# Graph attention on VectorE: one input of two operations read from PSUM, exponentials written twice by ScalarE

## The chip, the cores and the metric

The kernel runs on one core of a Trainium2 chip. The metric is the device time of one execution in microseconds (us). Engines are named as in the profile: PE (TensorE matmul), PEld (its weight load), DVE (VectorE), ACT (ScalarE), POOL (GpSimd), SP (SyncE). PSUM is the accumulator memory that TensorE writes and that DVE and ACT can read and write; SBUF is the large on-chip memory.

## The reference, cut to what matters

A two-layer graph network over 6250 nodes with 96 features and 106250 edges, sorted by destination. The change lies in the first layer, edge attention with 4 heads of 24 features:

```python
q = (embeds[rows] @ qW).reshape(e, HEADS, dh)
k = (embeds[cols] @ kW).reshape(e, HEADS, dh)
v = (embeds[cols] @ vW).reshape(e, HEADS, dh)
scores = jnp.clip(jnp.einsum('ehd,ehd->eh', q, k), -10.0, 10.0)
exp_s = jnp.exp(scores)
norms = jax.ops.segment_sum(exp_s, rows, num_segments=nvar)[rows]
w = exp_s / (norms + 1e-08)
res = jax.ops.segment_sum(w[:, :, None] * v, rows, num_segments=nvar).reshape(nvar, d)
return embeds + res
```

The second layer is a graph convolution (normalised sum of neighbours' rows by degree) with a skip branch and a mish.

## The kernel before

Nodes lie in 49 buckets of 128. The edge list is cut in 832 rows of 128 edges; a row that touches two buckets is worked on once for each, so there are 880 tiles, taken in 220 groups of four. A Python function called `attention` exists for PE, DVE and ACT; one call of it is one iteration of four groups (g = 0 to 3), and p = g % 2 picks the half of each double buffer. There are 55 iterations, most of them in hardware loops. No scheduler sets an order: each engine runs its rows as they are written, and semaphores tie the engines.

**Gathers.** POOL issues one indirect DMA for each of the 832 rows (line 485, `gathers_by_row0`): it fetches the keys and values of the row's 128 source nodes from `kv_table` in HBM into a ring of 64 places in `arena`, by indices that lie in SBUF (`partner`). SP (line 414) passes on the arrival of every fourth one ("quad"). POOL may be up to 16 quads ahead; in a ring turn it waits until a place has been copied out.

**One group.** ACT reads a register with the number of the last quad that the group needs (lines 649, 650), waits for it, and copies four ring rows to `got` (line 656). PE turns one-hot matrices (line 962) and multiplies them with Q, which gives every edge its query in `psB[p]` (line 977). DVE multiplies queries by keys (line 1482), compares bucket numbers with an iota to get one-hot rows of the degree count (`bkt_hot`, line 1491), sums the products per head (line 1499), clips the scores (line 1504) and makes the next one-hot matrices (lines 1470, 1465). ACT takes the exponential (line 670) into the last four columns of each edge's message `msg`. DVE multiplies the values by it, spread over the 24 features of each head (line 1518), into the other 96 columns. PE sums messages by destination (line 1006) into `psC[p]`, and DVE adds them to `sums` (line 1447), two groups later. PE also accumulates degrees in `psD` (line 997).

**Names.** `src_i`, `dst_i` in the profile are also the buffers of products and scores, and of messages. `psB0`, `psB1`, `psD` are PSUM banks of 512 float32 columns; `psB[p]` is used up to column 384 and `psD` up to column 50 in this stage. On ACT, after the last group's exponential come the register read and copies of the group after it, then two wide casts (lines 679, 688). Once per iteration, through most of the stage, ACT also counts edges below a bucket (line 699, a 128x832 activation). In the first 25 iterations DVE also adds the residual for two buckets right behind line 1518 (line 1530, two operations on SBUF). The last eight iterations hold other preparations for the second layer between them.

Of the kernel before, what the change touches and what calls it, by code (L numbers as in the profile page):

```python
# [19 lines left out]
ACT = mybir.ActivationFunctionType  # L20
# [5 lines left out]
P = 128  # L26
HEADS = 4
EPS = 1e-5
CLIP = 10.0
GRP = 4  # L30
# [29 lines left out]
def gnn_kernel(nc, x, src, dst, qW, kW, vW, W_gcn, b_gcn, W_lin, b_lin, out):  # L60
    N, D = x.shape
    E = src.shape[0]
    DH = D // HEADS
    MSG = D + HEADS
    NB = -(-N // P)
    NS = NB + 1
# [42 lines left out]
    with ctx:  # L109
# [3 lines left out]
        def ps(name):  # L113
            return ctx.enter_context(nc.psum_tensor(name, [P, 512], F32))

        def sem(name):
            return ctx.enter_context(nc.semaphore(name))
# [61 lines left out]
        iota_n = sb("iota_n", [P, P])  # L179
        iota_b = sb("iota_b", [P, P], BF16)  # L180
# [58 lines left out]
        psB = [ps("psB0"), ps("psB1")]  # L239
        turned_hot = [psA[n][:, 0:GRP * P // 2].bitcast(BF16) for n in range(2)]  # L240
        psC = [ps("psC0"), ps("psC1")]
        psD = ps("psD")
        psE = ps("psE")
        row_bank = [psE, psA[0], psA[1]]
        partner_bank = [psB[0], psB[1], psB[0]]
# [92 lines left out]
        s_red = sem("scores_summed")  # L338
        s_score = sem("scores_clipped")
        s_exp = sem("exponentials")  # L340
        s_msg = sem("messages_made")
        s_part = [sem("bucket_parts0"), sem("bucket_parts1")]
        s_y = sem("final_exp_in")
# [179 lines left out]
        def _(act):  # L523
            a = Chain(act, s_a)
# [135 lines left out]
            def attention(i, first, last=False):  # L660
                slots = load_slots(i * TPI + GRP, TPI)
                for g in range(GPI):
                    p = g % 2
                    G0 = i * GPI + g

                    act.wait_ge(s_score, G0 + 1)
                    if not (first and g < 2):

                        act.wait_ge(s_part[0], G0 - 1)
                    nc.scalar.activation(msg[:, p, :, D:MSG],  # L670
                                         score[:, p, :].rearrange("p (t h) -> p t h", h=HEADS),
                                         ACT.Exp).then_inc(s_exp, 1)
                    if not (last and g == GPI - 1):
                        lay_out(1 - p, G0 + 1, slots[g * GRP:(g + 1) * GRP], first and g == 0)

                    act.wait_ge(s_hotp, G0 + 3)

                    act.wait_ge(s_q, G0 + 1)
                    nc.scalar.copy(hotT[:, p, :], turned_hot[p]).then_inc(s_hotT, 1)  # L679
                    widen((g + 2) % 4, G0 + 2, first and g < 2)  # L680
# [162 lines left out]
        def _(pe):  # L843
# [137 lines left out]
            def attention(i, first):  # L981

                buckets = load_buckets(i * TPI + (LEAD + GRP), TPI)
                for g in range(GPI):
# [13 lines left out]
                                              start=False, stop=False, skip_group_check=True)  # L998
                    mm.then_inc(s_degmm, 1)
                    pe.wait_ge(s_msg, G0 + 1)  # L1000
                    pe.wait_ge(s_wide, G0 + 1)
                    if not (first and g < 2):

# [140 lines left out]
        def _(dve):  # L1144
# [264 lines left out]
                dve.wait_ge(s_flag, 1)  # L1409
            v = v0  # L1410

            nc.vector.memset(key_l[:, NT:NTP], float(2 * P))
            dve.wait_ge(s_act0, len(CHUNKS))

# [40 lines left out]
            def attention(i, first):  # L1455

                buckets = load_buckets(tile_b0, i * TPI, TPI)
                for g in range(GPI):
# [29 lines left out]
                    if not (first and g == 0):  # L1488
                        dve.wait_ge(s_degmm, G0)
                    columns = bkt_b[:, bass.ds(i * TPI + g * GRP, GRP)].rearrange("p (c a) -> p c a", a=1)  # L1490
                    nc.vector.tensor_tensor(
                        bkt_hot[:], iota_b[:, 0:NS].rearrange("p (a n) -> p a n", a=1).to_broadcast([P, GRP, NS]),
                        columns.to_broadcast([P, GRP, NS]), ALU.is_equal)
                    add(1)
                    dve.wait_ge(s_prod, G0 + 1)
                    if not (first and g < 2):

                        dve.wait_ge(s_exp, G0 - 1)
                    nc.vector.tensor_reduce(score[:, p, :], prod.rearrange("p t (h d) -> p (t h) d", d=DH),  # L1499
                                            AX.X, ALU.add).then_inc(s_red, 1)  # L1500
                    add(2)
# [12 lines left out]
                    for j in range(GRP):  # L1514
# [3 lines left out]
                    nc.vector.tensor_tensor(  # L1518
                        msg[:, p, :, 0:D].rearrange("p t (h d) -> p t h d", h=HEADS),
                        rows4[:, :, D:2 * D].rearrange("p t (h d) -> p t h d", h=HEADS),  # L1520
                        msg[:, p, :, D:MSG].rearrange("p t (h a) -> p t h a", a=1).to_broadcast([P, GRP, HEADS, DH]),
                        ALU.mult).then_inc(s_msg, 1)

            one_hots(0, 0, 0, 0)
# [172 lines left out]
```

## Time and profile before

| | |
|---|---|
| median of 3 runs | 2516.28 us (2513.39 to 2518.94) |
| the profiled execution | 2512.55 us, its span 2510.7 us |
| attention stage, first gather to last copy of a group | 266 us to 1364 us of the span |
| busy over the span | POOL 65%, DVE 64%, PE 59%, ACT 33% |
| mean granted TensorE clock | 0.595 |

The time of the profiled execution is its span and 1.9 us around it. Busy shares are averages over stages that have different limits, so they don't say what sets the time; the chain of waits and the rows by stage do. POOL's busy time holds only its gathers; the fixed pause between two gathers appears as idle time "issue". Until 266 us the kernel sorts the edge list and projects; after 1364 us come the layer norm, the second table and the second layer, whose own gathers (line 501) run at a fixed pace.

### The profile page before, as it was taken

The numbers are of one execution on the slowest core, as the hardware profiler recorded it, in microseconds if no ns is written. First come the engines' busy times: TensorE is split into PE (matmuls) and PEld (weight loads), VectorE is DVE, ScalarE is ACT, GpSimd is POOL, SyncE is SP. The second block draws the span as 40 slices with busy tenths as digits, with TensorE's granted clock in tenths as the row PEclk, the third lists the DMA queues.
The fourth block names the chain that finished last, engine by engine and source line by source line (L and its number), as shares of the span: only waits on it lengthen the run. The fifth ranks groups of instructions, "written<-read, shape, count | busy, mean of one in ns | idle before, by whom it ended". The sixth has DMA issues, their size and how long they took to land.

```text
span 2510.7 us, 44654 instructions
## 1 busy us (share of the span) xinstructions
PE 1469.4 (59%) x7701; PEld 1307.0 (52%) x7702; DVE 1612.5 (64%) x6538; ACT 828.2 (33%) x2576; POOL 1635.3 (65%) x1695
## 2 busy tenths in 40 slices
PE   0365677778777877878775545455555544444441
PEld 0133577777777777777665534444444433333331
DVE  9999777887787777787778544444444544343435
ACT  8742355555555555555443400000000000000003
POOL 0000677777777777777774277777777777777772
PEclk9966566666666576566676555555555555555555
DMA  2011322222222222222221111111111111111112
GB/s 57 8 40 46 94 75 75 75 76 76 75 75 77 77 75 77 77 76 76 78 76 47 51 40 39 39 39 39 39 39 39 39 39 39 40 39 39 39 39 52
DMA packets 91720, 140.59 MB, mean 56 GB/s; under 512 B 41200, under 2 KB 64112, under 8 KB 91664
## 3 DMA queue, kind: packets, MB, share of 16 engines
q0 software_dynamic: 67120, 124.14, 18.6%
q1 hardware_dynamic: 23552, 14.73, 2.0%
q10 hardware_dynamic: 992, 1.14, 0.1%
q14 instruction: 41, 0.34, 0.0%
q8 instruction: 15, 0.25, 0.0%
HBM read 128.85 MB, written 11.05 MB: 56 GB/s over the span
## 4 chain that ended last, share of the span: by engine, by line
POOL 47%; issue 25%; DVE 15%; ACT 4%; PE 3%; DMA 2%; ACTq 2%; DVEq 1%; POOLq 0%; SPq 0%
POOL arena L501 24%; POOL arena L485 22%; DVE arena L1210 4%; DVE arena L1211 4%; DVE sums L1447 2%; ACT arena L656 1%; DMA arena<-kv_table,partner 1%; DMA arena<-g_table,idx_ring 1%; PE psC L1120 1%; ACTq L650 1%; ACT src_i L699 1%; PE psC L1006 1%; ACTq L645 0%; PE psB L1079 0%; ACT arena L539 0%
## 5 line engine op out<-in xcount | busy, mean ns | idle before, releaser
L501 POOL DMA_INDIRECT arena<-g_table,idx_ring x832 | 790.2, 950 | 323.3 <-issue 250.7
L485 POOL DMA_INDIRECT arena<-kv_table,partner x832 | 823.7, 990 | 253.6 <-issue 248.5
L1120 PE MATMUL psC<-arena,hot 128*128 x1760 | 442.0, 433 | 445.2 <-SPq L428 328.7
L1447 DVE TENSOR_TENSOR sums<-sums,psC 128x100 f32 (+1 forms) x1760 | 441.5, 251 | 358.3 <-PE psC L1120 262.2
L1120 PEld LDWEIGHTS psC<-arena,hot 128*128 128x128 f32 x1760 | 391.6, 328 | 499.8 <-issue 499.8
L1006 PE MATMUL psC<-dst_i,hot 128*128 128x100 f32 x1760 | 375.2, 381 | 140.1 <-DVE dst_i L1518 138.8
L1006 PEld LDWEIGHTS psC<-dst_i,hot 128*128 128x128 f32 x1760 | 328.4, 279 | 164.3 <-issue 140.3
L977 PE MATMUL psB<-Q,hotT 128*128 x1768 | 381.3, 387 | 48.8 <-DVE src_i L1482 44.9
L977 PEld LDWEIGHTS psB<-Q,hotT 128*128 128x128 f32 x1768 | 350.3, 294 | 63.9 <-issue 63.0
L583 ACT COPY idx_ring<-pair 128x4 int32 (+1 forms) x208 | 39.9, 193 | 969.3 <-DMA arena<-g_table,idx_ring 969.3
L656 ACT COPY arena<-arena 128x192 f32 x880 | 244.1, 348 | 200.7 <-SPq L414 90.6
L1431 DVE TENSOR_SCALAR hot<-iota_n,key_l 128x128 f32<-128x128 f32 x880 | 201.9, 305 | 110.3 <-issue 110.2
L1482 DVE TENSOR_TENSOR src_i<-psB,arena 128x384 f32<-128x384 f32 x220 | 122.7, 558 | 205.8 <-ACT arena L656 171.5
L1470 DVE TENSOR_SCALAR low_hot<-iota_b,low_b 128x128 bf16<-128x128 bf16 x880 | 201.4, 265 | 0.0
L456 POOL DMA_INDIRECT rows<-list,tile_row_i x14 | 13.8, 988 | 254.3 <-DMA list<-arena 250.3
L1465 DVE TENSOR_SCALAR hot_b<-iota_b,key_l 128x128 bf16<-128x128 bf16 x880 | 171.0, 296 | 0.3
L670 ACT ACTIVATE dst_i<-src_i 128x16 f32<-128x16 f32 x220 | 47.4, 216 | 328.1 <-DVE src_i L1504 280.1
L688 ACT CAST hot<-hot_b 128x512 f32<-128x512 bf16 x222 | 136.9, 617 | 0.0
L1518 DVE TENSOR_TENSOR dst_i<-arena,dst_i 128x384 f32<-128x384 f32 x220 | 120.7, 549 | 13.4 <-ACT dst_i L670 13.4
L679 ACT CAST hotT<-psA 128x512 f32<-128x512 bf16 x220 | 126.5, 575 | 0.0
L962 PE MATMUL psA<-ident_b,hot_b 128*128 128x128 bf16 x888 | 125.0, 287 | 1.8 <-DVE hot_b L1431 1.8
L1499 DVE TENSOR_REDUCE src_i<-src_i 128x16 f32<-128x384 f32 x220 | 119.8, 544 | 0.0
(220 smaller groups left out, 1451.7 us busy)
## 6 DMA issues: line engine op xcount, KB each, us to landing
arena<-kv_table,partner POOLq DMA_INDIRECT x832
arena<-g_table,idx_ring POOLq DMA_INDIRECT x832, 2.4
kv_table<-hot SPq DMA_DIRECT2D x10, 480.0 KB, 2.9
g_table<-arena SPq DMA_DIRECT2D x10, 240.0 KB, 2.3
out_x<-arena SPq DMA_DIRECT2D x4, 480.0 KB
list<-pair ACTq DMA_DIRECT2D x1, 832.0 KB, 3.4
rows<-list SPq DMA_DIRECT2D x1, 768.0 KB, 4.9
list<-arena SPq DMA_DIRECT2D x2, 208.0 KB
```

The lines of the kernel that those rows point to most:

```text
L485: nc.gpsimd.indirect_dma_start(out=kv_ring[:, n % RING, :], out_offset=None, in_=table, in_offset=bass.IndirectOffsetOnAxis(ap=partner[:, ...
L501: nc.gpsimd.indirect_dma_start(out=ring[:, n, :], out_offset=None, in_=table, in_offset=bass.IndirectOffsetOnAxis(ap=idx_ring[:, n % TPI:n ...
L656: ins = nc.scalar.copy(got[:, p * GRP + j, :], kv_ring[:, bass.ds(slots[j], 1), :].rearrange("p a w -> p (a w)"))
L679: nc.scalar.copy(hotT[:, p, :], turned_hot[p]).then_inc(s_hotT, 1)
L688: nc.scalar.copy(hot[:, place, :, :], hot_b[:, place, :, :]).then_inc(s_wide, 1)
L977: mm = nc.tensor.matmul(psB[p][:, j * D:(j + 1) * D], hotT[:, p, j * P:(j + 1) * P], Q[:, bass.ds(b, 1), :].rearrange("p a d -> p (a d)"), ...
L1006: mm = nc.tensor.matmul(psC[p][:, j * MSG:(j + 1) * MSG], hot[:, g, j, :], msg[:, p, j, :], start=True, stop=True)
L1120: mm = nc.tensor.matmul(psC[p][:, j * D:(j + 1) * D], hot[:, g, j, :], row, start=True, stop=True)
L1431: ins = nc.vector.tensor_scalar((hot if k else hot_b)[:, g, j, :], (iota_n if k else iota_b)[:], key_l[:, bass.ds(i * TPI + (off * GRP + j ...
L1447: nc.vector.tensor_tensor(at, at, psC[p][:, j * width:(j + 1) * width], ALU.add).then_inc(s_add[k], 1)
L1465: return nc.vector.tensor_scalar(hot_b[:, ahead, j, :], iota_b[:], key_l[:, bass.ds(i * TPI + ((g + 3) * GRP + j), 1)], None, ALU.is_equal)
L1470: return nc.vector.tensor_scalar(low_hot[:, j, :], iota_b[:], low_b[:, bass.ds(i * TPI + (g * GRP + j), 1)], None, ALU.is_equal)
```

## The change

The exponentials get a second home in PSUM, behind the queries in the same bank (`exps[p]`, columns 384 to 400 of `psB[p]`). ACT runs the exponential twice for a group: first to `exps[p]`, then to the message's columns as before. The value product on DVE reads `exps[p]` instead of the SBUF copy. The copy in SBUF stays for PE's sum, which waits for its own new semaphore. The comparison of bucket numbers reads a float32 iota from 50 free columns of `psD` instead of the bfloat16 iota in SBUF; that iota is copied there once, before the stage.

```diff
+        exps = [psB[n][:, GRP * D:GRP * D + GRP * HEADS] for n in range(2)]
         psD = ps("psD")
+        iota_ps = psD[:, P:P + NS]
...
+        s_weight = sem("exponentials_as_columns")
...
                         act.wait_ge(s_part[0], G0 - 1)
+                    nc.scalar.activation(exps[p], score[:, p, :], ACT.Exp).then_inc(s_exp, 1)
                     nc.scalar.activation(msg[:, p, :, D:MSG],
                                          score[:, p, :].rearrange("p (t h) -> p t h", h=HEADS),
-                                         ACT.Exp).then_inc(s_exp, 1)
+                                         ACT.Exp).then_inc(s_weight, 1)
...
                     pe.wait_ge(s_msg, G0 + 1)
+                    pe.wait_ge(s_weight, G0 + 1)
...
+            v.link(nc.vector.tensor_copy(iota_ps, iota_n[:, 0:NS]))
...
                     nc.vector.tensor_tensor(
-                        bkt_hot[:], iota_b[:, 0:NS].rearrange("p (a n) -> p a n", a=1).to_broadcast([P, GRP, NS]),
+                        bkt_hot[:], iota_ps.rearrange("p (a n) -> p a n", a=1).to_broadcast([P, GRP, NS]),
                         columns.to_broadcast([P, GRP, NS]), ALU.is_equal)
...
-                        dve.wait_ge(s_exp, G0 - 1)
+                        dve.wait_ge(s_weight, G0 - 1)
...
-                        msg[:, p, :, D:MSG].rearrange("p t (h a) -> p t h a", a=1).to_broadcast([P, GRP, HEADS, DH]),
+                        exps[p].rearrange("p (t h a) -> p t h a", h=HEADS, a=1).to_broadcast([P, GRP, HEADS, DH]),
                         ALU.mult).then_inc(s_msg, 1)
```

On ACT, one group of a late iteration reads in the program before as follows (the exponential, then the register read and copies of the next group, then the cast of the turned one-hot matrices):

```order
L670 ACTIVATE dst_i<-src_i 128x4x4 [waits bucket_parts0,scores_clipped]
L650 TENSOR_LOAD tables
L650 ISA x2
L651 REGISTER_ALU
L656 ISA [waits messages_made,row_quads0_arrived]
L656 COPY arena<-arena 128x192
```

The same place in the changed program, where its lines stand three to four further down:

```order
L673 ACTIVATE psB1<-src_i 128x16 [waits bucket_parts0,scores_clipped]
L674 ACTIVATE dst_i<-src_i 128x4x4
L653 TENSOR_LOAD tables
L653 ISA x2
L654 REGISTER_ALU
L659 ISA [waits messages_made,row_quads0_arrived]
L659 COPY arena<-arena 128x192
```

One activation without a wait of its own has moved in between the exponential and the register read.

On DVE, the first rows of an iteration before, from the product of queries and keys to the sum per head (`psC` holds the messages' sums, `bkt_hot` the bucket comparison):

```order
L1482 TENSOR_TENSOR src_i<-psB0,arena 128x384 [waits tiles_laid_out,queries_of_edges]
L1485 REGISTER_ALU
L1446 ISA [waits bucket_parts0]
L1447 ISA [waits tiles_added0]
L1447 TENSOR_TENSOR sums<-sums,psC0 128x100
L1491 ISA [waits degree_products]
L1491 TENSOR_TENSOR bkt_hot<-iota_b,bkt_b 128x200
```

And in the changed program:

```order
L1488 TENSOR_TENSOR src_i<-psB0,arena 128x384 [waits tiles_laid_out,queries_of_edges]
L1491 REGISTER_ALU
L1452 ISA [waits bucket_parts0]
L1453 ISA [waits tiles_added0]
L1453 TENSOR_TENSOR sums<-sums,psC0 128x100
L1497 ISA [waits degree_products]
L1497 TENSOR_TENSOR bkt_hot<-psD,bkt_b 128x200
```

No row has moved there; the comparison's first input is now `psD`.

## Rows read from the trace of the kernel before

**Rows 1.** The page: the chain that ended last, by engine and by line.
```profile
POOL 47%; issue 25%; DVE 15%; ACT 4%; PE 3%; DMA 2%; ACTq 2%; DVEq 1%; POOLq 0%; SPq 0%
```
**Rows 2.** Line 485 alone: duration ns min/median/max; its engine's idle time (us, times).
```profile
L485 POOL DMA_INDIRECT arena<-kv_table,partner x832: 945/949/1604, 265.9 to 1342.0; - x167
...
  issue: 248.5, 815
```
**Rows 3.** Groups by line, 266 to 1343: count, busy us, mean ns, idle before.
```profile
L485 POOL DMA_INDIRECT arena<-kv_table,partner x832 | 823.7, 990 | 253.6 <-issue 248.5 <-ACT arena L656 3.4 <-DMA arena<-kv_table,partner 1.8
...
L1447 DVE TENSOR_TENSOR sums<-sums,psC 128x100 f32 x852 | 211.5, 248 | 0.1
...
L1482 DVE TENSOR_TENSOR src_i<-psB,arena 128x384 f32<-128x384 f32 x215 | 119.9, 558 | 203.4 <-ACT arena L656 170.7 <-issue 32.5
L1518 DVE TENSOR_TENSOR dst_i<-arena,dst_i 128x384 f32<-128x384 f32 x215 | 118.0, 549 | 13.4 <-ACT dst_i L670 13.4
...
L1491 DVE TENSOR_TENSOR bkt_hot<-iota_b,bkt_b 128x200 bf16<-128x200 bf16 x215 | 77.3, 360 | 0.0
```
**Rows 4.** Timeline, 819 to 832: start, duration us, engine, line.
```profile
819.69 0.55 DVE L1518 TENSOR_TENSOR dst_i<-arena,dst_i 128x384 f32<-128x384 f32 x1
...
819.81 1.25 POOL L485 DMA_INDIRECT arena<-kv_table,partner  x1 [0.30 <-issue]
...
821.20 0.36 DVE L1491 TENSOR_TENSOR bkt_hot<-iota_b,bkt_b 128x200 bf16<-128x200 bf16 x1
821.37 1.01 POOL L485 DMA_INDIRECT arena<-kv_table,partner  x1 [0.30 <-issue]
...
830.63 0.56 DVE L1482 TENSOR_TENSOR src_i<-psB,arena 128x384 f32<-128x384 f32 x1 [1.08 <-ACT arena L656]
830.67 0.95 POOL L485 DMA_INDIRECT arena<-kv_table,partner  x1 [0.30 <-issue]
```
**Rows 5.** Timeline around 708: a gather that starts just ahead of line 1530.
```profile
708.12 1.28 POOL L485 DMA_INDIRECT arena<-kv_table,partner  x1 [0.30 <-issue]
708.16 0.42 DVE L1530 TENSOR_TENSOR X<-X,H  x2
```
**Rows 6.** Gathers by line in two stretches, 266 to 765 and 765 to 1232.
```profile
L485 POOL DMA_INDIRECT arena<-kv_table,partner x385 | 382.2, 993 | 117.4 <-issue 114.0 <-ACT arena L656 2.4 <-DMA arena<-kv_table,partner 0.9
...
L485 POOL DMA_INDIRECT arena<-kv_table,partner x363 | 357.6, 985 | 110.7 <-issue 109.5 <-ACT arena L656 0.6 <-DMA arena<-kv_table,partner 0.6
```
**Rows 7.** The chain of work in order of time: last copy of five groups.
```profile
715.07 0.35 ACT arena L656
...
719.20 0.35 ACT arena L656
...
723.56 0.35 ACT arena L656
...
727.70 0.35 ACT arena L656
...
733.63 0.35 ACT arena L656
```
**Rows 8.** Timeline of ACT, two groups of the last iterations.
```profile
1250.83 0.22 ACT L670 ACTIVATE dst_i<-src_i 128x16 f32<-128x16 f32 x1 [1.18 <-DVE src_i L1504]
1251.68 1.11 ACT L656 COPY arena<-arena 128x192 f32 x4 [0.63 <-issue]
...
1254.96 0.22 ACT L670 ACTIVATE dst_i<-src_i 128x16 f32<-128x16 f32 x1 [1.18 <-DVE src_i L1504]
1255.80 1.11 ACT L656 COPY arena<-arena 128x192 f32 x4 [0.62 <-SPq L414]
```
**Rows 9.** Timeline of DVE at the same place.
```profile
1252.01 0.55 DVE L1518 TENSOR_TENSOR dst_i<-arena,dst_i 128x384 f32<-128x384 f32 x1
1252.89 0.56 DVE L1482 TENSOR_TENSOR src_i<-psB,arena 128x384 f32<-128x384 f32 x1 [0.33 <-ACT arena L656]
```
**Rows 10.** The last gather in the chain, and the stage's end, from the chain.
```profile
1232.53 2.60 DMA arena<-kv_table,partner
...
1364.47 0.61 ACT arena L656 x2
```

## The prediction

> **What bounds the kernel now.** I read the chain of waits first: half of it is POOL and a quarter is "issue" [rows 1]. Then line 485 alone: 832 gathers, and in front of nearly each one the same pause of 0.30 us (248.5 us over 815) which is a wait for nothing [rows 2]. So from 266 us on POOL never waits for anyone: its 823.7 us of gathers and 253.6 us of pauses [rows 3] fill the 1077 us until the last one. A gather costs 0.990 + 0.305 = 1.295 us, a quad of four 5.18 us. The reader should distrust one thing here: the chain sometimes steps from POOL to ACT, though the pause before that gather is the usual 0.30.
>
> The group loop (ACT copies, DVE multiplies, sums and clips, ACT takes the exponential, reads a register, copies for the next group) waits for arrivals. How near is it to being the bound itself? In a stretch where the chain runs through it and not through the gathers, its groups' last copies start at 715.07, 719.20, 723.56, 727.70, 733.63 [rows 7]: 18.56 us for four groups (the last, longer step holds the count of line 699). 208 quads feed 220 groups, so the gathers allow 4 x 5.18 x 208/220 = 19.58 us for four groups. The loop has a margin of only 1.0 us in 19.6.
>
> That lasts until the last landing in the chain, at 1232.53 + 2.60 us. By then (1232 - 266)/5.18 = 187 quads are through, which serve about 196 groups (one group in 18 needs no new quad). From there to the last copies at 1364 [rows 10] the loop itself, with the preparations for layer two between, sets the time, some 24 groups. After it nothing touches the change.
>
> **Why a gather can get shorter.** A gather takes 945 ns at least and 949 in the median, but 990 in the mean [rows 2, 3]. The timeline shows who stretches it: the one that starts at 819.81, just behind the value product (line 1518, 819.69), takes 1.25; the one under the bucket comparison of line 1491 takes 1.01; the one under the product of line 1482, which is as long but has one input in PSUM, takes 0.95 [rows 4]. Both slow cases have two SBUF inputs; the change gives both a PSUM input. The third operation with two SBUF inputs, the residual of line 1530, stretches one to 1.28 [rows 5] and stays as it is.
>
> Here a rule has to be weighed. The Trainium skill, SBUF — State Buffer, section Who interferes with whom, says in effect that a two-input operation with both inputs in SBUF holds up GpSimd's reads, but explains why such a tensor_tensor was not seen to stall DMA: descriptor generation needs the write side. By that explanation these gathers would not be stretched at all and the first term below would be nought; by the rows here it is not.
>
> **Part 1, the gathers.** From 765 to 1232, where line 1530 no longer runs, 363 gathers take 357.6 us; at the median they would take 363 x 0.949 = 344.5, so 13.1 us are stretch that lines 1518 and 1491 cause. From 266 to 765, 385 take 382.2 [rows 6] against 365.4, so 16.8; of these I leave to line 1530 its 25 pairs, each able to hold one gather by 1.28 - 0.95 = 0.33: 8.3 us. That leaves 8.5. Together **-21.6 us** on the path until 1232. Bounds: nothing, if a read of PSUM holds POOL as well (the nearest row, line 1482, speaks against it), and 13.1 + 16.8 = 29.9, if line 1530 costs nothing. I take 21.6. What is left of the stretch after 1232 saves nothing, since there the loop is the bound.
>
> **Part 2, the second exponential.** ACT gets one more activation in each group, between the exponential and the register read. It is on the loop: the copies of the next group come behind it. The exponential takes 0.22 us, and the copies begin 0.63 us after its end, the time of register read and waits [rows 8]. The engine has room in those 0.63 us; what counts is whether the register read starts later. Bounds: 0 if the read only waits its turn at the sequencer and that costs nothing, 0.22 us for each group if it waits until the second exponential is done. A step of copies (four in 1.11 us) shows that activations follow one another faster than their length, which speaks for less than the upper end. I take 0.06.
>
> **Part 3, DVE's two operations.** Is a read from PSUM slower? Line 1482 (384 elements, one input in PSUM) takes 558, line 1518 (384, both in SBUF) 549: 9 ns. Is a fast bfloat16 mode lost in line 1491? From 100 elements at 248 ns (line 1447) and 384 at 558 one gets 353 ns for 200; line 1491 takes 360 [rows 3], so it runs at the float32 rate already. I add 0.01 us a group for line 1491, which is in the loop; bounds -0.01 and +0.10 (the broadcast over 24 features and 4 tiles, which no row shows from PSUM). Line 1518 has cover: behind it DVE idles 0.33 us until the copies are there [rows 9]; without that cover its 9 ns would count. A sentence apart: the Trainium skill, VectorE: DVE Perf Modes, section The TRN2 errata, gives 120 cycles of fixed cost with a PSUM source against 58 from SBUF, at 0.96 GHz an estimate of 65 ns more; by that line 1491 would add 0.065 to each group and the 24 groups at the end would cost 1.5 us more. The 9 ns measured here decide.
>
> In total the loop grows by **0.07 us** a group. In the last 24 groups this is on the path: **+1.7 us**. Before, it eats margin: the gathers will bring four groups in 19.58 - 21.6/187 x 4 x 208/220 = 19.14 us, the loop takes 18.56 + 0.28 = 18.84. It stays under, but with 0.3 us instead of 1.0, and whenever a group needs no new quad, the loop starts some 5 us behind and takes longer to catch up. What is late at 1232 when it is not caught up cannot be read; between 0 and one quad (5 us), I take **+3 us**.
>
> **Part 4, small things.** The iota is copied once in front of the stage, at most 0.3 us: **+0.3**. DVE's wait before line 1499 changes its semaphore; what it waits for is two groups old. PE gets a third wait before line 1006; the second exponential starts with the value product and is much shorter (0.22 against 0.55), so it is never the last. Queued behind that wait are PE's sums and next queries. PE's own clock alternates with its load in this stage; I cost that at nothing, as the stretch of [rows 7] holds it already.
>
> **Sum.** -21.6 + 3 + 1.7 + 0.3 = -16.6 us. The profiled execution, 2512.55, would be 2496.0; the median of the runs lies 3.7 above it, so 2516.28 - 16.6 = **2499.7 us**.
>
> **The rivals.**
> (A) Forecast, gain of 10 to 20 us: 0.62.
> (B) The loop becomes the bound, and it ends slower. It decides at a growth of (19.14 - 18.56)/4 = 0.145 us a group. That the register read waits for the second exponential (0.22) and line 1491 grows by 0.08 makes 0.30: four groups then take 19.76, 0.18 more than today's 19.58, which over 196 groups is +9, and the last 24 add 24 x 0.30 = 7. With the 0.3 of the copy that is 2532 us. For: the margin is thin. Against: the engine is free for 0.63 us there. 0.07.
> (C) In between, growth of 0.15 to 0.25: at 0.22, four groups take 19.44, so 49 x 0.14 = -7, the end +5: 2515 us. Gains of 0 to 10 us: 0.12.
> (D) The change doesn't do what it could: a gather is held by a two-input operation whatever memory it reads, through its length or its output. Then only +1.7 + 0.3 are left, and up to 3: 2518 to 2521 us. Against it stands the gather under line 1482. 0.09.
> (E) More than forecast: the loop is never late at the hand-over and line 1530 costs some 3 us less, -24.6 + 2 = -22.6: 2493.7 us, at most -28. 0.10.
>
> **How the numbers follow.** A measurement of this kernel can tell about 0.2% (5 us) from no change. Faster by more than that: A, E and half of C: 0.78. Within: the rest of C, most of D: 0.13. Slower: B and a rest of D: 0.09. The range holds A, E to near its end, C, and stops short of D and B: 2490 to 2516.
>
> **What would show each step.** The mean of line 485 falls from 990 ns to about 965, with the count still 832 and the pause still 0.30, and gathers that start under the value product take 0.95. The new first exponential and the second stand 0.12 to 0.22 apart; between the first's end and the first copy there were 0.63 us, now about 0.69. The bucket comparison takes 360 to 370 ns. The last copy comes 15 to 17 us sooner than 1364. After it all distances are as before. The prediction is wrong if the pauses of POOL grow, if a gather under the PSUM-reading product is stretched, or if ACT's copies no longer wait for arrivals in the middle of the stage and the time there doesn't fall.

## The result, and the profile after

The changed kernel takes 2482.37 us (median of four runs, 2479.94 to 2484.08) against 2515.76 of the kernel before (four runs, too): ratio 0.9869, 95% interval 0.9853 to 0.9886. It is 33 us faster; forecast were 16.6, and the range ended at 2490. The two profiled executions, 2512.55 and 2483.21 us, differ by 29.3, and so do their spans (2510.7 and 2481.4). The account below is made against these two; that the medians differ by more has to do with the first of them, which was shorter than each of the four runs beside it (2513.39 at least).

The page of the changed kernel, its chain by engine and its two kinds of gathers (lines stand three to six further down: 488 was 485, 659 was 656, 673 is the new exponential and 674 the old, 1524 was 1518, 1497 was 1491):

```profile
POOL 48%; issue 25%; DVE 14%; PE 4%; ACT 4%; DMA 2%; ACTq 1%; DVEq 1%; POOLq 0%; SPq 0%
...
L504 POOL DMA_INDIRECT arena<-g_table,idx_ring x832 | 788.2, 947 | 331.2 <-issue 251.7
L488 POOL DMA_INDIRECT arena<-kv_table,partner x832 | 788.4, 948 | 253.5 <-issue 249.8
```

It answers to [rows 1] and [rows 3]. POOL's share is as it was, but its 832 gathers of the attention stage take 788.4 us instead of 823.7, and their pauses 253.5 as before: 35.3 us went, and all of them from the gathers themselves. Their mean, 948 ns, is now that of the second layer's gathers (947). The gathers alone, min/median/max:

```profile
L488 POOL DMA_INDIRECT arena<-kv_table,partner x832: 942/946/1218, 266.4 to 1306.9; - x167
```

Against [rows 2] the median has hardly moved; the tail has gone: 7 gathers took more than 1.0 us, where there were 149. The one of 1.22 us starts at 1231.4, beside a preparation for the second layer. The value product still lies over the start of a gather, as it did in [rows 4], but the gather no longer takes notice:

```profile
1216.32 0.54 DVE L1524 TENSOR_TENSOR dst_i<-arena,psB 128x384 f32<-128x384 f32 x1
1216.39 0.95 POOL L488 DMA_INDIRECT arena<-kv_table,partner  x1 [0.30 <-issue]
```

0.95 us, where one 0.12 us behind the product's start took 1.25. The gathers in the two stretches of [rows 6], 266 to 765 and 765 to 1202 us:

```profile
L488 POOL DMA_INDIRECT arena<-kv_table,partner x399 | 378.2, 948 | 121.6 <-issue 119.7 <-ACT arena L659 0.9 <-DMA arena<-kv_table,partner 0.9
...
L488 POOL DMA_INDIRECT arena<-kv_table,partner x350 | 331.2, 946 | 106.6 <-issue 105.7 <-DMA arena<-kv_table,partner 0.6 <-ACT arena L659 0.3
```

748 gathers took 382.2 + 357.6 = 739.8 us before; these 749 take 709.4. For equal numbers that is 31.4 us less by the time of the hand-over, the moment at which the gathers stop being the bound and the group loop takes over. The groups of operations on DVE and ACT in the stage:

```profile
L1524 DVE TENSOR_TENSOR dst_i<-arena,psB 128x384 f32<-128x384 f32 x220 | 119.8, 545 | 6.5 <-ACT psB L673 6.3
...
L1497 DVE TENSOR_TENSOR bkt_hot<-psD,bkt_b 128x200 bf16<-128x200 f32 x220 | 78.9, 359 | 0.0
...
L674 ACT ACTIVATE dst_i<-src_i 128x16 f32<-128x16 f32 x220 | 43.7, 199 | 0.0
L673 ACT ACTIVATE psB<-src_i 128x16 f32<-128x16 f32 x220 | 41.2, 187 | 325.9 <-DVE src_i L1510 292.5
```

Neither DVE operation got slower from PSUM (549 to 545 ns, 360 to 359). The exponential to PSUM takes 187 ns, the one to SBUF behind it 199. The loop on ACT, to be held against [rows 8]:

```profile
1219.40 0.19 ACT L673 ACTIVATE psB<-src_i 128x16 f32<-128x16 f32 x1 [1.18 <-DVE src_i L1510]
1219.52 0.20 ACT L674 ACTIVATE dst_i<-src_i 128x16 f32<-128x16 f32 x1
1220.24 1.11 ACT L659 COPY arena<-arena 128x192 f32 x4 [0.52 <-issue]
```

From the start of the first exponential to the first copy there are 0.84 us, as there were 0.85 before. The second activation cost the loop nothing there. Last, the hand-over and the end of the stage, from the chain:

```profile
1196.38 2.60 DMA arena<-kv_table,partner
...
1334.86 0.61 ACT arena L659 x2
```

The last landing in the chain comes 36 us sooner than in [rows 10] (it is that of a quad one earlier, which is 5 of them) and the last copies 29.6 us sooner. From there to the end of the span nothing changed.

### The profile page after: what moved, and what is told of

It reads as the page before. It is cut to its first block, busy times and chain, and to the rows that moved or that the text cites. A ratio compares the mean times of both kernels' runs of the same rounds, so it can differ in the third digit from the quotient of the medians.

```text
span 2481.4 us, 44909 instructions
## 1 busy us (share of the span) xinstructions
PE 1444.2 (58%) x7701; PEld 1278.5 (52%) x7702; DVE 1611.8 (65%) x6539; ACT 852.1 (34%) x2796; POOL 1597.7 (64%) x1695
## 4 chain that ended last, share of the span: by engine, by line
POOL 48%; issue 25%; DVE 14%; PE 4%; ACT 4%; DMA 2%; ACTq 1%; DVEq 1%; POOLq 0%; SPq 0%
POOL arena L504 24%; POOL arena L488 23%; DVE arena L1215 4%; DVE arena L1216 4%; DVE sums L1453 1%; DMA arena<-g_table,idx_ring 1%; PE psC L1125 1%; ACT arena L659 1%; DMA arena<-kv_table,partner 1%; PE psC L1011 1%; PE psB L1084 1%; ACT arena L542 0%; PE psB L981 0%; ACTq L653 0%; ACT src_i L703 0%
## 5 line engine op out<-in xcount | busy, mean ns | idle before, releaser
L488 POOL DMA_INDIRECT arena<-kv_table,partner x832 | 788.4, 948 | 253.5 <-issue 249.8
L1011 PE MATMUL psC<-dst_i,hot 128*128 128x100 f32 x1760 | 364.1, 372 | 127.1 <-DVE dst_i L1524 126.6
L981 PE MATMUL psB<-Q,hotT 128*128 x1768 | 367.2, 376 | 53.1 <-DVE src_i L1488 47.4
L1011 PEld LDWEIGHTS psC<-dst_i,hot 128*128 128x128 f32 x1760 | 318.8, 272 | 149.6 <-issue 124.9
L981 PEld LDWEIGHTS psB<-Q,hotT 128*128 128x128 f32 x1768 | 336.8, 283 | 70.8 <-issue 69.9
L1476 DVE TENSOR_SCALAR low_hot<-iota_b,low_b 128x128 bf16<-128x128 bf16 x880 | 206.5, 269 | 0.0
L673 ACT ACTIVATE psB<-src_i 128x16 f32<-128x16 f32 x220 | 41.2, 187 | 325.9 <-DVE src_i L1510 292.5
L1524 DVE TENSOR_TENSOR dst_i<-arena,psB 128x384 f32<-128x384 f32 x220 | 119.8, 545 | 6.5 <-ACT psB L673 6.3
L1505 DVE TENSOR_REDUCE src_i<-src_i 128x16 f32<-128x384 f32 x220 | 119.9, 545 | 0.0
```

What stands on the lines that cost most here:

```text
L488: nc.gpsimd.indirect_dma_start(out=kv_ring[:, n % RING, :], out_offset=None, in_=table, in_offset=bass.IndirectOffsetOnAxis(ap=partner[:, ...
L981: mm = nc.tensor.matmul(psB[p][:, j * D:(j + 1) * D], hotT[:, p, j * P:(j + 1) * P], Q[:, bass.ds(b, 1), :].rearrange("p a d -> p (a d)"), ...
L1011: mm = nc.tensor.matmul(psC[p][:, j * MSG:(j + 1) * MSG], hot[:, g, j, :], msg[:, p, j, :], start=True, stop=True)
L1476: return nc.vector.tensor_scalar(low_hot[:, j, :], iota_b[:], low_b[:, bass.ds(i * TPI + (g * GRP + j), 1)], None, ALU.is_equal)
```

## The experiments

The theory after the result: **a gather is held when, at or just behind its start, VectorE runs an operation with two SBUF inputs, and until shortly before that operation ends; an unbroken row of such operations holds it through.** The rivals: that the residual goes on costing its 8 us whatever stands ahead of it (the prediction), that it is the amount of work on VectorE, that the second exponential or the PSUM reads cost or bring something of their own, and that much of the time had been the loop's.

The table shares out what the 832 gathers of a profiled execution took above 946 ns each, in us, counted gather by gather from the timelines. Where the product held a gather and the residual behind it held on, the part up to 0.12 us before the product's end is put down to the product. In brackets: gathers. What is left in each row are small amounts of a few ns and a few gathers under other operations.

| run | product | residual, behind it | residual alone | comparison |
|---|---|---|---|---|
| before | 21.2 | 8.4 (25) | 0 | 3.7 (35) |
| changed kernel | 0 | 0 | 0.2 (2) | 0 |
| `e1_exps_only` | 0 | 0 | 0.4 (5) | 4.0 (32) |
| `e2_iota_only` | 29.6 | 8.0 (24) | 0.2 (1) | 0 |
| `e3_second_exp_only` | 25.4 | 8.4 (25) | 0 | 4.8 (43) |
| `e4_residual_moved` | 30.9 | 0 | 0.1 (2) | 7.4 (63) |
| `e8_waste_from_psum` | 0 | 0 | 1.3 (6) | 0 |

### Each half alone, and the second exponential alone

Run `e1_exps_only`: only the value product reads PSUM (edit against the changed kernel, which also loses the copy of the iota).

```diff
-                        bkt_hot[:], iota_ps.rearrange("p (a n) -> p a n", a=1).to_broadcast([P, GRP, NS]),
+                        bkt_hot[:], iota_b[:, 0:NS].rearrange("p (a n) -> p a n", a=1).to_broadcast([P, GRP, NS]),
```

> The value product reads the exponentials from PSUM and ACT writes them twice; the bucket comparison reads SBUF as before. Theory (a gather is held only when it starts under an operation with two SBUF inputs, until the unbroken row of such operations ends): the stretch by the value product goes, with all that the residual adds behind it, and only the 3 to 4 us under the bucket comparison stay: mean gather 952 ns, none over 1.15 us, time about 2486 us. Rival (the residual holds gathers by itself, as the prediction priced it): 8 us of stretch stay with the residual, mean 962 ns or more, gathers of 1.28 us remain, time about 2493 us.

Measured: 2488.37 us, before 2517.43; ratio 0.9890 (0.9873 to 0.9906). The gathers:

```profile
L488 POOL DMA_INDIRECT arena<-kv_table,partner x832: 942/949/1367, 266.4 to 1314.1; - x167
```

From the first to the last start they take 1047.7 us, 7.2 more than in the changed kernel, a mean of 956 ns: 4 above what was expected and 6 under the 962 or more of the rival. The time, too, lies between the two. The table decides: the comparison stretches by 4.0 us, and the residual, still there with both inputs in SBUF, by 0.4 and not by 8. It isn't without effect: five gathers started under it, and the longest of them took 1.10 us. (The one of 1.37 us, over the limit of 1.15 that the expectation set, starts at 1239 beside a preparation for the second layer.) Of the gain of 33 us, 29 are the value product's.

Run `e2_iota_only`: only the bucket comparison reads PSUM.

```diff
+            v.link(nc.vector.tensor_copy(iota_ps, iota_n[:, 0:NS]))
...
-                        bkt_hot[:], iota_b[:, 0:NS].rearrange("p (a n) -> p a n", a=1).to_broadcast([P, GRP, NS]),
+                        bkt_hot[:], iota_ps.rearrange("p (a n) -> p a n", a=1).to_broadcast([P, GRP, NS]),
```

> Only the bucket comparison reads its iota from PSUM; one exponential, value product from SBUF. Theory: the stretch of 3 to 4 us under the bucket comparison goes, that under the value product stays: mean gather 985 ns, time 2511 to 2514 us. Rival (the comparison gets slower by 0.065 us from a PSUM source): comparison 420 ns instead of 360, time no better than before, 2516 to 2518 us.

Measured: 2514.37 us, ratio 0.9987 (0.9978 to 0.9997), 3 us. The time fits to 0.4 us; the reading of the gathers doesn't, though it comes from an execution of 2518.5 us, the slowest of the ten:

```profile
L486 POOL DMA_INDIRECT arena<-kv_table,partner x832 | 825.9, 993 | 253.5 <-issue 248.9 <-ACT arena L657 2.7 <-DMA arena<-kv_table,partner 1.8
...
L486 POOL DMA_INDIRECT arena<-kv_table,partner x832: 942/946/1772, 266.6 to 1344.7; - x167
```

The mean is 993, not 985, and one gather took 1.77 us. The stretch under the comparison had gone (it takes 359 ns, so the rival of 420 is out), but the value product and what follows it held about as many gathers as before (109 against 113), and each for longer: 29.6 us in place of 21.2 under the product alone. Here the expectation missed: how much is stretched also depends on where in the row the gathers start.

Run `e3_second_exp_only`: both exponentials written, PSUM read by nobody (edit against the changed kernel; the comparison reads SBUF again).

```diff
                     nc.scalar.activation(exps[p], score[:, p, :], ACT.Exp).then_inc(s_exp, 1)
...
+                    dve.wait_ge(s_weight, G0 + 1)
...
-                        exps[p].rearrange("p (t h a) -> p t h a", h=HEADS, a=1).to_broadcast([P, GRP, HEADS, DH]),
+                        msg[:, p, :, D:MSG].rearrange("p t (h a) -> p t h a", a=1).to_broadcast([P, GRP, HEADS, DH]),
```

> ACT writes the exponentials to PSUM and to SBUF, but DVE reads both inputs of both operations from SBUF as before; the PSUM copy is read by nobody. Theory (the second exponential runs beside the register read and costs the loop nothing): time and steps of the loop as before, 4.13 us between copies, 2515 to 2518 us, and the mean gather stays 990 ns. Rival 1 (prediction, 0.06 us a group on the path at the end and a later hand-over): 2518 to 2521 us. Rival 2 (the register read waits for it, 0.2 us a group): 2525 us or more. Here the value product waits for the second exponential, which under no theory is late.

Measured: 2519.19 us, ratio 1.0007 (0.9997 to 1.0016). ACT in the last iterations:

```profile
1299.38 0.19 ACT L673 ACTIVATE psB<-src_i 128x16 f32<-128x16 f32 x1 [1.41 <-DVE src_i L1509]
1299.51 0.20 ACT L674 ACTIVATE dst_i<-src_i 128x16 f32<-128x16 f32 x1
1300.24 1.11 ACT L659 COPY arena<-arena 128x192 f32 x4 [0.53 <-issue]
```

0.86 us from exponential to copy: the second one costs 0.01 us in the loop or nothing. The usual step between copies behind the hand-over, 4.14 us, is that of the kernel before. The median lies in the range of the prediction (2518 to 2521) and not in the theory's (2515 to 2518), but it is only 1.8 us above that of the kernel before beside it (2517.43), and its interval takes in no change. What it excludes is the case in which the register read waits (2525 or more). The expected mean gather of 990 ns was missed: it is 996, in one of the slower executions (2521.71), with not one operation of VectorE changed but its wait.

### The residual by itself

Run `e4_residual_moved`: the kernel before, its residual moved to where no other operation with two SBUF inputs is near.

```diff
+                    if rest and g in (1, 2):
+                        residual(i * 2 - 3 + g)
                     add(2)
...
-                attention(i, False)
-                residual(i * 2 - 2)
-                residual(i * 2 - 1)
+                attention(i, False, True)
```

> The kernel before, with the two residual operations of an iteration moved from right behind the value product to behind the sum per head of the second and third group, where their neighbours have one SBUF input at most. Theory: the residual holds a gather for long only as the continuation of the value product, so gathers of 1.59 us and 1.28 to 1.32 us go, at most 1.26 us stays; the mean falls from 990 to about 982 ns, time 2509 to 2513 us. Rival (it holds gathers by itself wherever it stands, 0.33 us each): the mean stays at 990 ns and gathers of 1.28 us start under the residual, time 2515 us.

Measured: 2521.96 us, ratio 1.0019 (1.0010 to 1.0029): slower by 4, and both expectations missed on the time. The longest gather is now 1432 ns (1604 before; the theory had 1.26 us at most), and what the residual does alone can be read from single gathers:

```profile
L485 POOL DMA_INDIRECT arena<-kv_table,partner x832: 942/949/1432, 266.6 to 1347.5; - x167
```

```profile
307.78 0.25 DVE L1532 TENSOR_TENSOR X<-X,H  x1
307.84 1.01 POOL L485 DMA_INDIRECT arena<-kv_table,partner  x1 [0.31 <-issue]
...
500.90 0.25 DVE L1532 TENSOR_TENSOR X<-X,H  x1
501.04 0.95 POOL L485 DMA_INDIRECT arena<-kv_table,partner  x1 [0.30 <-issue]
```

The first starts 0.19 us before the residual operation ends and is 0.06 late; the second starts 0.11 us before the end and is not late. So the residual does hold gathers by itself. The clearest case stands in a run described below, `e8_waste_from_psum`, in which the product (line 1534 there) reads PSUM and can't be what holds:

```profile
655.29 0.55 DVE L1534 TENSOR_TENSOR dst_i<-arena,psB 128x384 f32<-128x384 f32 x1
655.75 1.25 POOL L490 DMA_INDIRECT arena<-kv_table,partner  x1 [0.30 <-issue]
655.75 0.42 DVE L1546 TENSOR_TENSOR X<-X,H  x2
```

1.25 us, and the pair starts with the gather. In the changed kernel a gather that starts 0.05 us ahead of the pair, under a product that reads PSUM, is not held:

```profile
654.77 0.95 POOL L488 DMA_INDIRECT arena<-kv_table,partner  x1 [0.30 <-issue]
654.82 0.41 DVE L1536 TENSOR_TENSOR X<-X,H  x2
```

What the residual costs therefore depends on how many gathers start under it. In the kernel before, the product caught one in each of the 25 iterations and the pair held on, 8.4 us in all; alone the pair meets few (2 in the changed kernel, 6 in `e8_waste_from_psum`).

Moving it away still brought nothing: from the first to the last start the gathers take 1080.9 us against 1076.1. The 8.4 us behind the product went, but the product itself now held for 30.9 us in place of 21.2 and the comparison for 7.4 in place of 3.7. The stage fell into another alignment.

### The dose: the same throwaway operation from SBUF and from PSUM

Runs `e7_waste_from_sbuf` and `e8_waste_from_psum`: the changed kernel with one more product ahead of the value product, whose result nobody uses. The two differ in the memory of one input, and in nothing else.

```diff
+                    dve.wait_ge(s_weight, G0 + 1)
+                    if not (first and g == 0):
+                        dve.wait_ge(s_waste, G0)
+                    nc.vector.tensor_tensor(
+                        waste.rearrange("p t (h d) -> p t h d", h=HEADS),
+                        rows4[:, 0:2, D:2 * D].rearrange("p t (h d) -> p t h d", h=HEADS),
+                        msg[:, p, 0:2, D:MSG].rearrange("p t (h a) -> p t h a", a=1).to_broadcast([P, 2, HEADS, DH]),
+                        ALU.mult).then_inc(s_waste, 1)
```

(in the twin, `exps[p][:, 0:2 * HEADS]` in place of `msg`).

> The changed kernel with a throwaway product in each group, ahead of the value product: 192 elements, both inputs in SBUF, about 0.35 us, its result used by nobody. Theory (a gather that starts from 0.05 us before to 0.1 us ahead of the end of an operation with two SBUF inputs waits for its end): gathers of 1.0 to 1.18 us come back where they start under it, the mean rises from 948 to 951 to 960 ns, and the value product behind it, with its PSUM input, adds nothing to that. Rival (what slows the gathers is the amount of work on VectorE at that place): as much stretch here as in the twin run with the PSUM input. Time 2486 to 2496 us, as the loop grows too.

> The twin: the same throwaway product, its second input from the PSUM copy of the exponentials. Theory: no gather is stretched by it, mean 948 ns; the time is 2482 us plus what 0.26 us more on VectorE does to the loop, and 2 to 8 us under the SBUF twin. Rival (amount of work): mean and time as in the twin.

Measured against 2516.51 before: 2492.63 us, ratio 0.9907 (0.9890 to 0.9923), and 2486.59 us, ratio 0.9878 (0.9860 to 0.9897). The gathers as groups, SBUF first:

```profile
L490 POOL DMA_INDIRECT arena<-kv_table,partner x832 | 797.0, 958 | 253.5 <-issue 247.4 <-ACT arena L661 4.3 <-DMA arena<-kv_table,partner 1.8
```

```profile
L490 POOL DMA_INDIRECT arena<-kv_table,partner x832 | 791.8, 952 | 253.6 <-issue 249.7 <-ACT arena L661 2.1 <-DMA arena<-kv_table,partner 1.8
```

And one meeting in each, a gather that starts 0.04 us before the throwaway product. From SBUF:

```profile
519.32 1.21 POOL L490 DMA_INDIRECT arena<-kv_table,partner  x1 [0.30 <-issue]
519.36 0.34 DVE L1529 TENSOR_TENSOR waste<-arena,dst_i 128x192 f32<-128x192 f32 x1
519.63 0.54 DVE L1534 TENSOR_TENSOR dst_i<-arena,psB 128x384 f32<-128x384 f32 x1
```

From PSUM:

```profile
518.86 0.95 POOL L490 DMA_INDIRECT arena<-kv_table,partner  x1 [0.30 <-issue]
518.90 0.34 DVE L1529 TENSOR_TENSOR waste<-arena,psB 128x192 f32<-128x192 f32 x1
519.16 0.54 DVE L1534 TENSOR_TENSOR dst_i<-arena,psB 128x384 f32<-128x384 f32 x1
```

1.21 against 0.95 us, with all else alike. That shows the cause: the second SBUF input, and neither the length of the operation nor the work on VectorE. The value product that follows in the same row, with its PSUM input, lets the gather go. The difference of the medians is 6 us, and the slowest run from PSUM (2488.84) is faster than the fastest from SBUF (2490.04); the gathers' sums differ by 5.2. Counted as in the table, the product from SBUF holds 36 gathers, for 7.7 us, and that from PSUM none. The twin's mean of 952 ns missed the expected 948 by a little, and it is 4 us slower than the changed kernel, 3.4 of them in the gathers (791.8 against 788.4). Of these 1.1 are the residual's, which met six gathers here; most of the rest is a median of 949 in place of 946 ns, which nothing here explains.

### Where the two rhythms meet

Run `e9_product_ahead`: the kernel before, with the value product ahead of the four operations on `hot_b`.

```diff
-                    if not (first and g == 0):
-
-                        dve.wait_ge(s_hotp, G0)
-                        dve.wait_ge(s_wide, G0)
-                    for j in range(GRP):
-                        ins = one_hot(j)
-                    ins.then_inc(s_hot[0], 1)
                     dve.wait_ge(s_exp, G0 + 1)
                     nc.vector.tensor_tensor(
...
                         ALU.mult).then_inc(s_msg, 1)
+                    if not (first and g == 0):
+
+                        dve.wait_ge(s_hotp, G0)
+                        dve.wait_ge(s_wide, G0)
+                    for j in range(GRP):
+                        ins = one_hot(j)
+                    ins.then_inc(s_hot[0], 1)
```

> The kernel before, all in SBUF and one exponential, with the value product put ahead of the four one-hot operations on hot_b, so some 0.65 us earlier in its group. Theory with lock (a group that waits for its gathers always starts 0.13 us after their arrival, so the value product always falls on the same place of the next gather's start, 0.1 us before it, the worst one; moved by 0.65 us it falls between two starts): the stretch falls to half or less, mean gather 950 to 970 ns, time 2490 to 2505 us. Rival (where the two meet is chance): mean 985 to 995 ns and 2513 to 2518 us.

Measured: 2504.91 us, ratio 0.9956 (0.9940 to 0.9973). The median is at the edge of the expected range, but the profile speaks for the rival: mean 986 ns.

```profile
L485 POOL DMA_INDIRECT arena<-kv_table,partner x832 | 820.0, 986 | 253.6 <-issue 246.6 <-ACT arena L656 5.2 <-DMA arena<-kv_table,partner 1.8
```

The profiled execution took 2514.63 us and the three others 2504.35 to 2505.20, so the profile doesn't show what the median has. That the alignment matters is supported; that it is locked to one place is not, and it stays open.

### The loop behind the gathers

Runs `e5_register_early` (on the changed kernel) and `e6_before_register_early` (on the kernel before): ACT reads the register with the next group's last quad before it waits for the scores.

```diff
+                    if not (last and g == GPI - 1):
+                        quad = quad_of(G0 + 1)
                     act.wait_ge(s_score, G0 + 1)
...
-                        lay_out(1 - p, G0 + 1, slots[g * GRP:(g + 1) * GRP], first and g == 0)
+                        lay_out(1 - p, G0 + 1, slots[g * GRP:(g + 1) * GRP], first and g == 0, quad)
```

> The changed kernel with ACT's register read (number of the last quad that the next group needs) ahead of the wait for the scores instead of behind the two exponentials. Theory (from the last landing in the chain on, and in catching up, the loop of copies, product, sum, clip, exponential, register read sets the time): the step between copies falls from 4.13 by 0.3 us or so where the loop is the bound, about 30 groups at the end bring 5 to 10 us, time 2473 to 2478 us. Rival (PE at its lower clock or VectorE is the bound right behind it, 3.9 us a group): gain under 3 us.

> The kernel before, all in SBUF, with only ACT's register read put ahead of the wait for the scores. Theory (gathers bound it to 1235 us, the loop from there): the gathers are as stretched as before or nearly so, mean 980 to 1000 ns; the gain is that of the end alone, 8 to 11 us as on the changed kernel, time 2505 to 2509 us. Rival (most of the time between 266 and 1235 us was the loop's, not the gathers'): 15 us or more.

Measured on the changed kernel: 2473.25 us, ratio 0.9827 (0.9811 to 0.9844), 9 us under the changed kernel's 2482.37. ACT now goes straight from the exponentials to the copies:

```profile
1299.97 0.19 ACT L678 ACTIVATE psB<-src_i 128x16 f32<-128x16 f32 x1 [1.30 <-DVE src_i L1515]
1300.10 0.20 ACT L679 ACTIVATE dst_i<-src_i 128x16 f32<-128x16 f32 x1
1300.20 1.11 ACT L662 COPY arena<-arena 128x192 f32 x4
```

0.23 us in place of 0.84. The time is the expected one, and so is the place: behind the hand-over the usual step between copies falls from 4.13 to 3.75 us, and from the copies of group 197 of 220, the first behind the hand-over, to the last ones the stage takes 119.9 us in place of 130.2.

Measured on the kernel before: 2494.34 us, ratio 0.9912 (0.9896 to 0.9929). That is 22.6 us under 2516.93, in the rival's range and not in the theory's. ACT goes from its one exponential to the copies in 0.22 us:

```profile
1259.80 0.22 ACT L675 ACTIVATE dst_i<-src_i 128x16 f32<-128x16 f32 x1 [1.31 <-DVE src_i L1509]
1260.02 1.11 ACT L659 COPY arena<-arena 128x192 f32 x4
```

With two exponentials it was 0.23, so the second is as good as free without the register read behind it, too. The gathers say where the rest is from:

```profile
L485 POOL DMA_INDIRECT arena<-kv_table,partner x832 | 810.4, 974 | 253.4 <-issue 247.9 <-ACT arena L659 3.4 <-DMA arena<-kv_table,partner 1.8
```

Their sum fell by 13.3 us (823.7 to 810.4), and their mean of 974 ns missed the 980 or more that was expected. Only what falls before the hand-over shortens the path: the 748th gather starts 9.7 us sooner (1232.5 to 1222.8), and so do the copies of group 197 (1235.3 to 1225.6). The last group's copies start 18.0 us sooner (1364.0 to 1346.0). So of the 19.3 us between the two profiled spans (2510.7 and 2491.4) 9.7 are gathers that were less stretched, with the same operations on VectorE at other moments, 8.3 fall between the hand-over and the end of the stage, as the theory had it (8 to 11), and 1.3 behind the stage. The rival, that the loop had been the bound before the hand-over, doesn't hold: the pauses of POOL are unchanged at 253.4. What the theory missed was that a faster loop also shifts the meetings.

Run `e10_register_and_product`: the changed kernel with the early register read and the product ahead.

> The changed kernel with the register read early and the value product ahead of the four hot_b operations as well. Theory: gathers at 948 ns, so nothing to gain before the hand-over; behind it PE gets the messages 0.65 us sooner in each group, which only helps where PE is the last: 2468 to 2474 us, at most 5 under the run with the early register read. Rival (the one-hots, now later, become the last for PE): 2474 to 2480 us.

Measured: 2467.17 us, ratio 0.9799 (0.9783 to 0.9816), the fastest of all: 15 us under the changed kernel and 0.8 under the expected range. The mean gather is 950 ns. The 6 us beside `e5_register_early` are uncertain: the two were measured on different occasions, and their intervals touch (0.9811 to 0.9844 there).

## Why the prediction was right or wrong

**What bounds the kernel: right.** POOL's gathers until the hand-over, then the loop. The pauses stayed at 0.30 us, and the gain up to the hand-over, 31, is the gathers' own.

**Part 1, the gathers: right mechanism, one term wrong.** The step that failed is the 8.3 us of stretch that were left to the residual of line 1530 after the change, as it "stays as it is". The term was -21.6 and measured -31.4. As a price of the kernel before, 8.3 was right: the pair added 8.4 us, in 25 gathers. But in each of these the gather had started under the value product, and the residual carried the hold on (in three of them the pair started only 0.01 or 0.02 us behind the gather and may have held it by itself). An instance of the full row in the kernel before:

```profile
392.27 0.55 DVE L1518 TENSOR_TENSOR dst_i<-arena,dst_i 128x384 f32<-128x384 f32 x1
392.38 1.59 POOL L485 DMA_INDIRECT arena<-kv_table,partner  x1 [0.30 <-issue]
392.74 0.41 DVE L1530 TENSOR_TENSOR X<-X,H  x2
```

The product ends at 392.82 and the residual at 393.15; the gather is late by 1.59 - 0.95 = 0.64, which is the time from its start to 393.02. The row of [rows 5], read as a gather that the residual holds, is of this kind as well: the value product there runs from 707.69 to 708.24, over the gather's start at 708.12. With the product reading PSUM such a gather is let go, and of the 8.4 us 0.2 were left: a residual operation holds by itself only what starts under it or, as `e7_waste_from_sbuf` and `e8_waste_from_psum` have it, 0.01 or 0.02 us ahead of it. The upper bound that the text gave, 29.9, was nearly right. What goes beyond it, 1.5 us, is of the size of the median's change (946 in place of 949 ns, 2.2 us over 748 gathers).

**Part 2, the second exponential: wrong term of the sum, 0.06 us a group.** Measured 0 to 0.01 (0.84 against 0.85 us, and `e3_second_exp_only`). The text had seen that the engine has room behind the exponential, and priced it in spite of that.

**Part 3, DVE's two operations: right within 0.01 us,** 549 to 545 and 360 to 359 ns. (Between the rows for 100 and 384 elements the value for 200 is 357 ns, and not 353; the measured 360 fits it better.) The fixed cost that the Trainium skill, VectorE: DVE Perf Modes, section The TRN2 errata, gives for a PSUM source above that for SBUF, an estimate of 65 ns, does not show in these two operations. Of the other rule that was weighed, the row decided rightly: the gathers were held. The Trainium skill, SBUF — State Buffer, section Who interferes with whom, states beside its explanation that a two-input operation from SBUF contends with a GpSimd instruction that reads SBUF; a gather reads its indices there, and the twins `e7` and `e8` agree.

**The hand-over, +3: wrong, the second step that failed.** It was the price of a thinner margin in a loop that had grown. The loop did not grow (4.13 us between copies behind the hand-over, before and after), and at the hand-over nothing was late: the 748th gather starts 31.1 us sooner (1232.5 to 1201.4), and the group that had started its copies at 1235.3 started them at 1204.2, which is 31.1 as well.

**Part 4, +0.3: not shown.** The first gather starts at 266.4 us in place of 265.9, but so it does in `e1_exps_only` and `e3_second_exp_only`, which have no copy of the iota.

**The last groups, +1.7: near by luck.** Behind the hand-over 1.5 us were lost (31.1 to 29.6), but not by the reason given: the usual step between copies is as before, and the difference lies in single groups between the preparations. From run to run this stretch varies as much without a pattern: 128.7 us in the kernel before, 130.2 in the changed one, 126.6 in `e1_exps_only`, 128.5 in `e3_second_exp_only`.

In sum 31.4 instead of 21.6 gained, and about 2 instead of 5.0 given back, which makes 29.3 of the profiled execution instead of 16.6. The medians, 33 us apart with an interval of 29 to 37, have the rest in the spread of the runs. Rival E, which took 3 us off the residual and the hand-over out, was the nearest and got 0.10; the measured gain lies beyond its bound of 28, and the low end of the range (2490) was cut short even of that.

## What to carry to other kernels

Where POOL issues gathers back to back, look at the spread of their durations: a minimum and median that agree, with a long tail, mean that something else holds them, and the timeline shows what runs at the start of the long ones. If it is a VectorE operation with two SBUF inputs, give it one input from PSUM; the further activation on ACT that this took cost 0.01 us or nothing here, with a register read behind it and without. Before an effect is shared out between two neighbours in a row, look for an instance of each alone, and ask what the second does when the first no longer starts the hold.

## What the runs showed of the hardware that was not expected

A gather is sensitive at its start only. One that began well ahead of the value product was not stretched by it, one 0.12 us behind its start took 1.25 us [rows 4]. The added time is that from the gather's start to 0.12 or 0.13 us before the operation's end: in [rows 4] 820.24 - 819.81 - 0.12 = 0.31 us, in `e7_waste_from_sbuf` 519.70 - 519.32 - 0.12 = 0.26. A pair of operations with two SBUF inputs passes the hold on without a gap (1.59 us above, 1.77 in `e2_iota_only`).

Two inputs from SBUF are not the only thing that holds. A one-hot operation (bfloat16, one tensor from SBUF) does it as well, for as long as it has left less 0.12 us, which is little as it takes 0.25 us itself; from the changed kernel:

```profile
853.41 0.41 DVE L1476 TENSOR_SCALAR low_hot<-iota_b,low_b 128x128 bf16<-128x128 bf16 x2
853.63 1.00 POOL L488 DMA_INDIRECT arena<-kv_table,partner  x1 [0.30 <-issue]
```

What happens to a gather that starts up to 0.05 us ahead of such an operation depends on what runs in front. In `e2_iota_only` one at 392.99 starts 0.04 us ahead of the product while a one-hot operation still runs, and takes 1.74 us, to the end of the residual; in both throwaway twins a one-hot operation was running, too. In the kernel before one at 1199.21 starts 0.02 us ahead of the product, with VectorE idle until then, and takes 0.95. But the pair of the residual, behind a product that reads PSUM, holds from 0.01 or 0.02 us ahead (1.25 us above). What tells these cases apart is not shown.

How many gathers are caught depends on timing that has nothing to do with either engine's work: with the same operations on VectorE the 832 gathers took 823.7 us before and 810.4 with the register read moved on ACT. A change that shifts a loop in time can so seem to gain or cost 10 us on a kernel that has such meetings; the changed kernel hardly has them any more.
